# A convolution block with a recurrent layer: order of work behind the last chunk, and where the statistics of Wx are taken

**Profile.** One profiled execution on the slowest core, in us unless ns is written; L12 is line 12 of the kernel. 1 busy time (PEld: TensorE's weight loads), 2 busy tenths in 40 slices (PEclk: granted clock), 3 DMA queues, 4 the chain that ended last, 5 costly groups with the idle time before them and its releaser, 6 DMA issues.

```text
span 1232.0 us, 21146 instructions
## 1 busy us (share of the span) xinstructions
PE 1155.1 (94%) x6017; PEld 1090.1 (88%) x6017; DVE 960.0 (78%) x1254; ACT 875.5 (71%) x1825; POOL 759.1 (62%) x690
## 2 busy tenths in 40 slices
PE   5999999999999999999999999999999995999860
PEld 4999999999999999999999999999999994655540
DVE  5487878777877777777777777777778786998768
ACT  3677777777777777777778777777777763776530
POOL 3466666666666666666666666666666651069991
PEclk9999999999999999999999999999999996999985
DMA  9366666666767676768686868686866459639997
GB/s 146 75 126 130 128 128 130 131 131 125 134 125 134 123 135 125 133 128 182 129 184 124 186 126 186 127 184 127 184 130 157 101 115 308 284 136 371 416 391 306
DMA packets 404172, 207.67 MB, mean 169 GB/s; under 512 B 359904, under 2 KB 393600, under 8 KB 402048
## 3 DMA queue, kind: packets, MB, share of 16 engines
q1 hardware_dynamic: 402976, 206.37, 71.4%
q10 hardware_dynamic: 1120, 0.50, 0.2%
HBM read 78.35 MB, written 77.07 MB: 126 GB/s over the span
## 4 chain that ended last, share of the span: by engine, by line
PE 82%; POOL 5%; DVE 4%; ACT 3%; issue 3%; DMA 2%; SPq 1%; ACTq 0%; DVEq 0%; POOLq 0%
PE bank L536 66%; PE bank L619 5%; PE bank L560 2%; PE bank L566 2%; PE bank L567 2%; PE bank L569 2%; PE bank L568 2%; PE bank L561 2%; DVE wxB L1029 1%; POOL wxB L831 1%; POOL wxA L831 1%; DMA wxB<-wx_scratch 1%; ACT wxB L744 1%; POOL extra L831 1%; DMA work<-x 1%
## 5 line engine op out<-in xcount | busy, mean ns | idle before, releaser
L536 PE MATMUL bank<-operands 128*128 128x392 f32 (+2 forms) x4608 | 875.0, 347 | 1.9 <-POOL operands L769 1.9
L536 PEld LDWEIGHTS bank<-operands 128*128 128x128 f32 x4608 | 843.7, 189 | 8.9 <-issue 2.3
L982 DVE RECIPROCAL extra<-extra 128x392 f32<-128x392 f32 x128 | 332.4, 2596 | 170.8 <-ACT extra L705 170.8
L784 POOL TENSOR_TENSOR operands<-extra,operands 128x392 fp32r<-128x392 f32 x128 | 132.5, 1035 | 200.7 <-ACT operands L719 200.7
L683 ACT ACTIVATE work<-bank,extra 64x56 f32<-64x56 f32 (+2 forms) x192 | 110.1, 573 | 191.0 <-PE bank L536 190.2
L784 POOL TENSOR_TENSOR operands<-work,operands 128x392 fp32r<-128x392 f32 x128 | 132.5, 1035 | 112.0 <-DVE operands L954 112.0
L776 POOL TENSOR_TENSOR operands<-work,operands 128x392 fp32r<-128x392 f32 (+1 forms) x128 | 126.6, 989 | 59.3 <-ACT operands L683 59.2
L796 POOL TENSOR_TENSOR work<-extra 128x392 f32<-128x392 f32 x128 | 134.1, 1048 | 8.8 <-DVE extra L982 8.6
L949 DVE SCALAR_TENSOR_TENSOR work<-extra,work 128x392 f32<-128x392 f32 x128 | 120.6, 942 | 13.3 <-DVE extra L942 10.6
L713 ACT ACTIVATE extra<-bank 64x392 f32<-64x392 f32 x256 | 125.6, 491 | 7.1 <-PE bank L569 5.5
L769 POOL TENSOR_TENSOR operands<-work,operands 128x392 fp32r<-128x392 f32 x128 | 120.6, 965 | 12.2 <-ACT operands L667 12.2
(11 more groups left out here) (104 smaller groups left out, 1140.6 us busy)
## 6 DMA issues: line engine op xcount, KB each, us to landing
operands<-operands SPq DMA_DIRECT2D x512, 98.0 KB, 2.2
work<-x SPq DMA_DIRECT2D x64, 392.0 KB, 6.2
t_scratch<-work SPq DMA_DIRECT2D x256, 98.0 KB, 2.8
wx_scratch<-work SPq DMA_DIRECT2D x64, 392.0 KB, 5.8
wxB<-wx_scratch SPq DMA_DIRECT2D x9, 1568.0 KB, 11.4
wxA<-wx_scratch SPq DMA_DIRECT2D x7, 1568.0 KB, 6.8
wxB<-t_scratch SPq DMA_DIRECT2D x14, 784.0 KB, 10.3
wxA<-t_scratch SPq DMA_DIRECT2D x14, 784.0 KB, 7.7
```

The lines of the kernel that those rows point to most:

```text
L536: mm = pe.matmul(o[:, a - first:b - first, :], wk[:, n_conv, half, blk, dx, :], src[:, rows, dx:dx + W], start=(n == 0), stop=(n == last))
L784: pool.tensor_tensor(lo[:, n, :], whole[:, n, :], f32(hi[:, n, :]), ALU.subtract).then_inc(signal, 1)
L982: dve.reciprocal(rs_t[:, n, :], sd_t[:, n, :]).then_inc(rs_done, 1)
```

**Starting point.**

| what | before |
|---|---|
| time, median of 3 runs | 1235.11 us (1233.84 to 1236.05) |
| the profiled execution: time, span | 1233.84 us, 1232.0 us |
| TensorE matmuls, busy | 1155.1 us, 94% of the span |
| VectorE, busy | 960.0 us, 78% |
| ScalarE, busy | 875.5 us, 71% |
| GpSimd, busy | 759.1 us, 62% |
| statistics of Wx, L962 on VectorE, x128 | 116.6 us, 911 ns each |

**Task.**

```python
# x: (32, 64, 56, 56) f32; every step in f32
x = x + relu(bn2(conv3x3(relu(bn1(conv3x3(group_norm(x)))))) + group_norm(x))
t = x.reshape(32, 64, 3136).transpose(0, 2, 1)          # tokens
t = t + attention(layer_norm(t))                        # few keys: one constant row for each head
z = layer_norm(t)                                       # over the 64 channels
Wx = z @ W.T
Wx = (Wx - mean(Wx)) * rsqrt(var(Wx) + 1e-5) * gamma + beta   # mean and variance over all images and tokens
y[s] = sigmoid(Wx[:, s] + y[s - 1] @ V.T)               # a scan over the tokens
x = t + y                                               # back to (32, 64, 56, 56)
```

**Modification.** In the last turn, the store of Wx that came ahead of the last chunk's pairing comes behind it. Also there, the deviations of the last chunk (127) are computed ahead of the variance of chunk 126. In every slot ScalarE writes the squares' high part first and then copies U. The statistics of Wx are taken four slots later, from the buffer in its own order, once the image is complete; those of the last image stay where they were.

```diff
+        BN_LAG = WX_LAG + CPI
@@ SyncE
-                    if began(it, k, ST_LAG) and k - ST_LAG < SLOTS and (k - ST_LAG) % CPI == CPI - 1:
-                        sp.wait_ge(wx_done, g - ST_LAG + 1)
-                        late = k < ST_LAG
-                        store_wx(it - late, (k - ST_LAG) // CPI % UNROLL)
+                    lag = ST_LAG + 1 if last and k == SLOTS - 1 else ST_LAG
+                    if (began(it, k, lag) and k - lag < SLOTS and (k - lag) % CPI == CPI - 1
+                            and not (last and k == SLOTS - 2)):
+                        sp.wait_ge(wx_done, g - lag + 1)
+                        late = k < lag
+                        store_wx(it - late, (k - lag) // CPI % UNROLL)
@@ TensorE (variance and deviations: the bodies as before)
+                    late_d = last and k == SLOTS + D_LAG - 1
+                    if late_d:
+                        deviations(it, k)
                     if began(it, k, V_LAG) and k - V_LAG < SLOTS:
+                        variance(it, k)
+                    if began(it, k, D_LAG) and k - D_LAG < SLOTS and not late_d:
+                        deviations(it, k)
@@ ScalarE
                             i = act.activation(sq_f[half, n, :], bank[half, 0:CN], ACT.Square)
                         i.then_inc(sq_f_done, 1)
+                        act.wait_ge(sq_f_done, g - D_LAG + 1)
+                        act.activation(sq_hi[:, n, :], sq_f[:, n, :], ACT.Copy).then_inc(sq_h, 1)
                         for half, bank in ((halves[1], psE), (halves[0], psO)):
                             i = act.activation(u_t[half, n, :], bank[half, 0:CN], ACT.Copy)
                         i.then_inc(u_done, 1)
-                        act.wait_ge(sq_f_done, g - D_LAG + 1)
-                        act.activation(sq_hi[:, n, :], sq_f[:, n, :], ACT.Copy).then_inc(sq_h, 1)
@@ VectorE
-                    if began(it, k, WX_LAG) and k - WX_LAG < SLOTS:
-                        j = (k - WX_LAG) // CPI
+                    if began(it, k, BN_LAG) and k - BN_LAG < SLOTS - CPI * last:
...
-                        dve.wait_ge(wx_done, g - WX_LAG + 1)
-                        dve.bn_stats(wx_st[:, g - WX_LAG, :], wx_part(j, (k - WX_LAG) % CPI)).then_inc(wxs_done, 1)
+                        cc, j = (k - BN_LAG) % CPI, (k - BN_LAG) // CPI
+                        dve.wait_ge(wx_done, g - BN_LAG + CPI - cc)
+                        dve.bn_stats(wx_st[:, g - BN_LAG, :], wx_t[:, j % 2, cc * CN:(cc + 1) * CN]).then_inc(wxs_done, 1)
...
+                    if last and SLOTS - CPI <= k - WX_LAG < SLOTS:
+                        dve.wait_ge(wx_done, g - WX_LAG + 1)
+                        dve.bn_stats(wx_st[:, g - WX_LAG, :], wx_part((k - WX_LAG) // CPI, (k - WX_LAG) % CPI)
+                                     ).then_inc(wxs_done, 1)
```

More of the change, by code:

```diff
@@ L546, in conv1, with variance, deviations @@
                 conv(ps1[k % 2], xn_hi, xn_lo, 0, ODD_START[c], ODD_COUNT[c], 1).then_inc(c1_done, 1)
+            def variance(it, k):
+                g = it * SLOTS + k
+                n = (k - V_LAG) % 2
+                pe.wait_ge(sq_l, g - V_LAG + 1)
+                need(pe, sd_done, g - V_LAG)
+                pe.matmul(psV[:, 0:CN], average, sq_lo[:, n, :], start=True, stop=False)
+                pe.matmul(psV[:, 0:CN], average, sq_hi[:, n, :], start=False, stop=True).then_inc(v_done, 1)
+            def deviations(it, k):
+                g = it * SLOTS + k
+                pe.wait_ge(paired, 64 * (g - D_LAG + 1))
+                need(pe, sq_f_done, g - D_LAG)
+                need(pe, u_done, g - D_LAG)
+                pe.matmul(psE[:, 0:CN], lo_even, pair_hl[:, 0, :], start=True, stop=False)
+                pe.matmul(psE[:, 0:CN], w_even, pair_hl[:, 0, :], start=False, stop=True)
+                pe.matmul(psO[:, 0:CN], lo_odd, pair_hl[:, 1, :], start=True, stop=False)
+                pe.matmul(psO[:, 0:CN], w_odd, pair_hl[:, 1, :], start=False, stop=True).then_inc(d_done, 1)
             def turn(it, last):
@@ L960, in turn @@
                             dve.wait_ge(gn_stats, pair[2] * CPI)
-                        dve.wait_ge(wx_done, g - WX_LAG + 1)
-                        dve.bn_stats(wx_st[:, g - WX_LAG, :], wx_part(j, (k - WX_LAG) % CPI)).then_inc(wxs_done, 1)
-                        if last and k == WX_LAG:
+                        cc, j = (k - BN_LAG) % CPI, (k - BN_LAG) // CPI
+                        dve.wait_ge(wx_done, g - BN_LAG + CPI - cc)
+                        dve.bn_stats(wx_st[:, g - BN_LAG, :], wx_t[:, j % 2, cc * CN:(cc + 1) * CN]).then_inc(wxs_done, 1)
+                        if last and k == BN_LAG:
                             dve.wait_ge(wxs_done, MOST)
                             dve.bn_aggr(wx_most, wx_st.rearrange("p a b -> p (a b)")[:, 0:MOST * 6]).then_inc(most_done, 1)
-                        if last and k == WX_LAG + 1:
+                        if last and k == BN_LAG + 1:
                             dve.wait_ge(most_done, 1)
```

**Forecast.** TensorE was taken to bound the kernel from 30 to 500 us, so only the drain's chain could change: 3.2 + 0.9 - 1.2 - 0.4 = 2.5 us less, giving 1232.5 us, range 1231.0 to 1234.5 us.

**Effect.** New time over old: 0.9977, so close to no change.

The changed kernel takes 1231.42 us (median of 10 runs, 1229.11 to 1233.04) against 1233.85 us of the kernel before (10 runs in turn with it, 1232.66 to 1236.05): ratio 0.9977 over all these runs (0.9980 by the two medians), 95% interval 0.9968 to 0.9985. The profiled execution took 1231.7 us, its span is 1229.9 us.

What follows compares the result with a forecast made beforehand.

Steps and rivals of the forecast that it cites:

- The main loop neither gains nor loses: 30 to 500 us: TensorE busy 469.61 of 470.00 us; shorter statistics and ScalarE's new order cost or save nothing.
- the last chunk takes what chunk 126 took: Drain, from t's store issue to first deviation: chunk 127 takes 5.68 us instead of 8.70, 3.0 us less.
- The last chunk's t comes 0.2 us earlier: Drain: the t of the last chunk may come some 0.2 us earlier.
- The squares gain 0.9 us: Drain, ScalarE: the squares' high part no longer waits for the 0.98 us of U, 0.9 us less.
- the reordered variance costs 1.2 us: Drain: chunk 126's variance behind chunk 127's deviations puts two matmuls and a 0.59 us root on the chain, about 1.2 us more.
- another 0.4 us through the reciprocal of chunk 126: Drain: this reciprocal comes late and holds Wx and the statistics of chunk 126, about 0.4 us more.
- The scan and the additions simply start earlier: After the drain: scan and additions follow one another and only start earlier; no size of their own given.
- The way to a slower kernel: Drain: pairing stays late while chunk 126's root and reciprocal wait; some 2.6 us more, 1237.7 us; chance of slower 0.06.

**Why the prediction was right in its time, and which of its steps missed.**

The kernel was forecast 2.5 us faster, in a chain from the last chunk's pairing to the scan, and it became 2.43 us faster by the medians (ratio 0.9977); the scan starts 2.32 us earlier in the trace. The forecast time of 1232.5 us was counted from a median of 1235.11 us; measured in turn with the changed kernel (1231.42 us), the kernel before took 1233.85 us. The main cause is the store of Wx that stood in the SyncE queue ahead of the last chunk's stores of t and its pairing. With that store alone moved the kernel ran at 0.9966 of the kernel before (0.9954 to 0.9978); with it alone put back into the changed kernel, at 0.9992 (0.9983 to 1.0001). That the sum came so near is in part luck: steps missed both ways.

Step by step:

- *The main loop neither gains nor loses.* This missed. From the variance just past 60 us to the one near 996 us it became 0.68 us shorter (931.73 to 931.05 us), about a quarter of the gain, and by ScalarE's order: with the squares' high part first as the only edit it took 931.03 us, with the statistics alone 932.11, with the store alone 931.60; all five kernels with the high part first lie between 931.03 and 931.10, all three with U copied first between 931.60 and 932.11. The row that showed TensorE busy 469.61 of 470.00 us was read as no wait at all; the missing 0.39 us were one wait for a pairing transfer, and the slot that holds it is 0.67 us shorter in the changed kernel (7.91 us instead of 8.58), so this one slot makes up the difference. The new order brings the pairing forward: the operation that makes t shrank from 942 to 769 ns (778 with ScalarE's order as the only edit, 947 with the statistics alone). With that order as the only edit the pairing of this slot began 0.99 us earlier against the matmuls, and TensorE did not wait although one of the transfers again took 1.56 us to issue (1.65 before).
- *With the store of Wx away, the last chunk takes what chunk 126 took, 5.68 us from t's stores to its deviations instead of 8.70: 3.0 us less.* The stores of t did go back from 4.44 to 1.33 us, but the whole was 6.97 us, only 1.73 less. What was left out is that both pairings share one buffer, so the second waits until the deviations of chunk 126 have read it: 1.52 us between t's stores and the pairing. With a buffer of its own for the last pairing it was 5.65 us, and the kernel ran at 0.9962 (0.9948 to 0.9976).
- *The last chunk's t comes 0.2 us earlier.* It came 1.17 us earlier (stores of t at 1015.07 instead of 1016.24): 0.53 us from what lies ahead of the drain, 0.64 within it, where TensorE waited 0.47 us instead of 1.21 for the squares' low part ahead of the last matmuls of the convolution. This step and the one above are not independent, because a t that comes earlier waits longer for the shared buffer: with the store of Wx alone moved, t's stores stood as far behind the main loop as before (19.37 us after the variance near 996 us, 19.36 in the kernel before), the pairing waited only 0.50 us, and from t's stores to the deviations it was 6.05 us. In the changed kernel the deviations of chunk 127 came 2.90 us earlier where 3.2 were forecast, and 0.53 of these lie ahead of the drain. Two misses of opposite sign, then, not one right term.
- *The squares gain 0.9 us, and the reordered variance costs 1.2 us and another 0.4 us through the reciprocal of chunk 126: 0.7 us more.* The trace has 14.84 instead of 14.26 us from the deviations to the scan, 0.58 us more. The parts: squares first alone 13.60 us, so 0.66 gained; deviations ahead of the variance 14.84 against 13.54 without it, so 1.30 lost, against the 1.6 forecast. Both were sized too large, and the errors cancel in part. With the variance put back in front the kernel ran at 0.9959 (0.9946 to 0.9972).
- *The scan and the additions simply start earlier.* This held: from the scan's start to the end of the span it was 192.8 us before and 193.0 after; over all the traces taken it lies between 192.3 and 193.8 us.
- *The way to a slower kernel: the pairing stays late while root and reciprocal of chunk 126 wait for the deviations of chunk 127, 2.6 us more in the drain.* With the store of Wx put back into the changed kernel both were so: the drain was 1.18 us longer than before, not 2.6, and the kernel was not slower (0.9992).

So the change holds two parts that gain (the store of Wx, and the squares' high part first, which alone ran at 0.9984, 0.9975 to 0.9993), one that makes no measurable difference (the statistics, 0.9995, 0.9987 to 1.0004) and one that loses by the traces (the deviations ahead of the variance, 1.30 us), though there the intervals with and without it overlap.

**What to carry to other kernels.**

Look for a large store ahead of a small transfer in the same queue. Here two stores of t took 4.44 us to issue behind the store of Wx and 1.33 us without it, and the pairing behind them was as much later; the same issue one chunk earlier (1.33 us) gave it away. But before taking the earlier chunk's time as the new one, look for the next wait on the same path, here a buffer that both chunks share (1.52 us). And a busy share near the whole, here 469.61 of 470.00 us, can still hold a wait: the list of waits shows it. Reordering the work of TensorE did not help here, where ScalarE still took the root of chunk 126 first: 1.30 us more from the deviations to the scan.

**What the runs showed of the hardware.**

The order of two ScalarE instructions changed how long a VectorE instruction takes. In the timeline of the kernel before, GpSimd makes Wx while VectorE makes t:

```profile
256.58 0.97 POOL L796 TENSOR_TENSOR work<-extra 128x392 f32<-128x392 f32 x1
...
256.64 1.25 DVE L949 SCALAR_TENSOR_TENSOR work<-extra,work 128x392 f32<-128x392 f32 x1
```

and in that of the changed kernel, where GpSimd is done sooner with the squares, the same two are:

```profile
256.20 0.98 POOL L810 TENSOR_TENSOR work<-extra 128x392 f32<-128x392 f32 x1 [0.18 <-DVE extra L1000]
...
256.79 0.71 DVE L963 SCALAR_TENSOR_TENSOR work<-extra,work 128x392 f32<-128x392 f32 x1
```

Both times VectorE's instruction ends 0.32 to 0.34 us after GpSimd's (257.55 and 257.89; 257.18 and 257.50), however early it began; in other slots it takes 0.63 us. The Trainium skill, "SBUF — State Buffer", section "Who interferes with whom", says that a VectorE instruction with two inputs in SBUF contends with a GpSimd instruction that reads SBUF. The traces agree: of the 128 instructions that make t, 78 took longer than 0.66 us in the kernel before and 92 in the changed one, and each of these ended 0.30 to 0.37 us after the GpSimd instruction that makes Wx. So VectorE's is held until GpSimd's ends; that the rest then takes about 0.33 us and not 0.63 shows that some of it is done by then. Where GpSimd's ended at most 0.32 us after VectorE's had begun, VectorE's took 0.63 to 0.65 us.

The statistics of Wx over 392 elements took 911 ns when read with a step of 56 elements and 560 ns when read in the buffer's own order, from the same buffer on the same engine.
